# A three-stage decoder layer: weight loads behind the first stacks, and a product of weights one step later

**Profiler page.** One profiled execution on the slowest core, in us unless ns is written; L12 is line 12 of the kernel. 1 busy time (PEld: TensorE's weight loads), 2 busy tenths in 40 slices (PEclk: granted clock), 3 DMA queues, 4 the chain that ended last, 5 costly groups with the idle time before them and its releaser, 6 DMA issues.

```text
span 675.4 us, 17480 instructions
## 1 busy us (share of the span) xinstructions
PE 643.5 (95%) x6141; PEld 463.0 (69%) x6141; DVE 501.2 (74%) x1820; ACT 346.8 (51%) x788; POOL 274.6 (41%) x492
## 2 busy tenths in 40 slices
PE   7798899999999999999999999999999999979785
PEld 5446677777777777777777777777777776657453
DVE  4647587878788787888778787878878787866462
ACT  2134546465554647565464647465564646526431
POOL 3133536344344535434344535434343634404311
PEclk9899999999999999999999999999999999979998
DMA  8851616152351616053251616143161614300000
GB/s 265 239 159 54 182 40 196 37 167 80 98 154 47 171 55 194 32 147 102 74 166 46 181 54 183 43 133 116 54 180 40 191 45 134 95 16 11 8 16 16
DMA packets 46880, 71.28 MB, mean 106 GB/s; under 512 B 3760, under 2 KB 39280, under 8 KB 43760
## 3 DMA queue, kind: packets, MB, share of 16 engines
q1 hardware_dynamic: 46832, 70.67, 35.1%
HBM read 41.30 MB, written 29.36 MB: 105 GB/s over the span
## 4 chain that ended last, share of the span: by engine, by line
PE 83%; DVE 7%; ACT 3%; DMA 2%; issue 2%; POOL 2%; SPq 0%; ACTq 0%; POOLq 0%; DVEq 0%
PE acc L876 8%; PE misc L876 8%; PE misc L882 7%; PE acc L1136 5%; PE acc L1083 4%; PE col_ps L1108 4%; PE misc L1160 4%; PE row_ps L943 4%; PE row_ps L876 3%; PE col_ps L1056 2%; PE row_ps L1116 2%; PE row_ps L965 2%; PE misc L890 2%; PE acc L1141 2%; PE misc L1014 2%
## 5 line engine op out<-in xcount | busy, mean ns | idle before, releaser
L437 POOL TENSOR_TENSOR rstd<-vare,minus_half 128x2 f32<-128x2 f32 (+1 forms) x48 | 38.7, 805 | 181.3 <-DVE nmean L647 140.6
L430 POOL TENSOR_TENSOR parts<-rest,parts 128x512 bf16<-128x512 f32 x32 | 38.0, 1190 | 154.6 <-ACT parts L494 154.6
L720 DVE CUSTOM_DVE_ANT_0 unused<-row_ps,CST 128x256 f32<-128x256 f32 x256 | 92.7, 420 | 8.2 <-issue 7.8
L422 POOL TENSOR_SCALAR_AFFINE_SELECT PT<-PT 128x512 f32<-128x512 f32 x128 | 81.7, 639 | 0.0
L588 ACT ACTIVATE PT<-col_ps 128x512 f32<-128x512 f32 x128 | 69.7, 602 | 22.8 <-PE col_ps L1110 22.8
L876 PE MATMUL acc<-XT,W 128*128 128x256 f32 x256 | 72.8, 393 | 0.3 <-DMA XT<-in_xT 0.3
L753 DVE RECIPROCAL rsum<-acc 128x128 f32<-128x128 f32 (+1 forms) x64 | 36.9, 615 | 31.5 <-PE acc L1083 31.4
L710 DVE TENSOR_REDUCE nmax<-row_ps 128x4 f32<-128x512 f32 x64 | 43.7, 685 | 12.1 <-PE row_ps L938 10.7
L943 PE MATMUL row_ps<-K,Q 96*128 96x256 bf16 x256 | 50.7, 280 | 1.8 <-DVE nmax L720 1.0
L876 PEld LDWEIGHTS acc<-XT,W 128*128 128x128 f32 x256 | 43.1, 190 | 13.3 <-issue 8.6
L588 ACT ACTIVATE PT<-row_ps 128x512 f32<-128x512 f32 x64 | 38.1, 595 | 24.1 <-PE row_ps L1116 24.1
(11 more groups left out here) (167 smaller groups left out, 1719.7 us busy)
## 6 DMA issues: line engine op xcount, KB each, us to landing
stacks_dram<-parts SPq DMA_DIRECT2D x32, 384.0 KB, 4.1
Q<-stacks_dram SPq DMA_DIRECT2D x16, 768.0 KB, 5.7
K<-stacks_dram SPq DMA_DIRECT2D x16, 768.0 KB, 5.3
stacks_dram<-parts SPq DMA_DIRECT2D x32, 256.0 KB, 3.8
XT<-in_xT SPq DMA_DIRECT2D x16, 256.0 KB, 5.6
stacks_dram<-parts SPq DMA_DIRECT2D x32, 128.0 KB, 4.1
XR<-in_x SPq DMA_DIRECT2D x16, 256.0 KB, 2.5
CT<-in_ctxT SPq DMA_DIRECT2D x16, 256.0 KB, 5.5
```

The lines of the kernel that those rows point to most:

```text
L422: nc.gpsimd.affine_select(p, p, [[0, 4], [1, P]], ALU.is_ge, fill_zero, base=0, channel_multiplier=-1).then_inc(select1, 1)
L430: nc.gpsimd.tensor_tensor(parts[:, i, 2, :, :].rearrange("p m t -> p (m t)"), rest[:, i, :], parts[:, i, 1, :, :].rearrange("p m t -> p (m ...
L437: nc.gpsimd.tensor_tensor(rstd[:, i:i + norms, :], vare[:, i:i + norms, :], minus_half[:, 0:2 * norms].rearrange("p (n q) -> p n q", q=2), ...
L720: last = nc.vector.tensor_tensor_reduce(unused[:, h, :], row_ps[:, (j + 1) % 2, u * S:u * S + S], mask_last[:], -1.0, 3.0e38, ALU.add, ALU ...
```

**Starting point.**

| what | value |
|---|---|
| median of 3 runs | 676.83 us (675.75 to 677.42) |
| the profiled execution, its span | 677.16 us, 675.4 us |
| TensorE matmul busy | 643.5 us, 95% of the span |
| VectorE, ScalarE, GpSimd busy | 501.2, 346.8, 274.6 us |
| granted TensorE clock, whole span | 0.987 of full speed |
| DMA moved | 71.28 MB, mean 106 GB/s |

**Reference program.**

```python
x = _layernorm(x + _L0_attn_ref(x, w_qkv, w_out))              # A: 16 heads, window 128, prefix 16
x = _layernorm(x + _L0_xattn_ref(x, ctx, ctx, wq, bq, wk, bk, wv, bv, 1))   # B: one head, causal
x = _layernorm(x + _L0_ffn_ref(x, ...))                        # C: nested attention, 8 heads
# in B:
qp = q @ wq.T + bq
kp = k @ wk.T + bk
weights = qp @ kp.T / 16     # causal softmax, then the product with vp
```

**Change tried.** The loads of the weights of stages A and B (all but the projections' own) go into a function that is called after the first K stack has been issued; the loads of stage C's weights move to the end of step 1. In step 0 the parts of Q and K are written in another order, high parts first. `fold2` is cut into four pieces that stand behind the score products 8 to 11 of step 1; the widened bias that it needs is made by GpSimd in step 1 and no longer by VectorE; ScalarE takes the result before the exponentials of step 1. The engines wait for both sets of weights at step 2.

```diff
             load(CST[:], consts, consts_in)
-            load_weights(((W1o, w1_oT), (W2k, w2_k), (W2q, w2_q), (W2v, w2_vT)), weights_in)
-            load(B2[:], b2, weights_in)
-            load(B2v[:], bv2.partition_broadcast(P), weights_in)
+            def load_weights2():
+                load(B2[:], b2, weights_in)
+                load_weights(((W2q, w2_q), (W2k, w2_k), (W1o, w1_oT), (W2v, w2_vT)), weights_in)
+                load(B2v[:], bv2.partition_broadcast(P), weights_in)
...
                     bounce_out(0, 0, high1, count(2 * p + 1), q_out1)
+                    if fixed(t) and t == 0:
+                        bounce_out(1, 0, high1, 2, k_out1)
+                        bounce_out(0, 1, mid1, 1, q_out1)
+                        next_input()
+                        bounce_out(1, 1, mid1, 2, k_out1)
+                        bounce_out(0, 2, low1, 1, q_out1)
+                        bounce_out(1, 2, low1, 2, k_out1)
                         stack(Q1[:, odd], 0, q_out1)
...
                     stack(K1[:, odd], 1, k_out1)
...
                 if fixed(t) and t == 0:
+                    load_weights2()
+                if early(t):
                     load_weights3()
...
+                if early(t):
+                    pool.wait_ge(weights_in, 16 * 6)
+                    nc.gpsimd.tensor_copy(bk_wide[:], B2[:, 1, :].unsqueeze(2).broadcast_to([P, 2, P]))\
+                        .then_inc(bias_ready2, 1)
...
                         copy_V1(t, odd)
+                    if early(t) and k == 0:
+                        fold2()
...
-                nc.vector.tensor_copy(bk_wide[:], B2[:, 1, :].unsqueeze(2).broadcast_to([P, 2, P])).then_inc(const_ready, 1)
...
                 if early(t):
-                    pe.wait_ge(fold_ready2, 3)
-                    keep_busy(6, "c1")
+                    keep_busy(12, "c1")
...
                 for j in range(N_SC1):
                     if on("A", t):
                         A2_scores(t, j, q1, k1)
...
+                    if early(t) and j >= 8:
+                        fold2(j - 8)
...
+                if early(t):
+                    pe.wait_ge(fold_ready2, 3)
                 if on("A", t):
                     A4(t, 0)
-                if fixed(t) and t == 0:
-                    fold2()
```

More of the change, by code:

```diff
@@ L206, in build @@
         rowsums2 = sem("rowsums2")
-        folded2, fold_ready2 = sem("folded2"), sem("fold_ready2")
+        folded2, fold_ready2, bias_ready2 = (sem(n) for n in ("folded2", "fold_ready2", "bias_ready2"))
         max3, msplit3, mcopy3, norm3, ln3 = (
@@ L294, in wait_weights @@
         def wait_weights(eng, t):
-            if fixed(t) and t == 1:
+            if fixed(t) and t == 2:
                 eng.wait_ge(weights_in, 16 * 6)
-            if fixed(t) and t == 2:
                 eng.wait_ge(weights3_in, 16 * 10)
@@ L374, in run @@
                     bounce_out(0, 0, high1, count(2 * p + 1), q_out1)
-                    bounce_out(0, 1, mid1, count(2 * p + 1), q_out1)
-                    bounce_out(0, 2, low1, count(2 * p + 1), q_out1)
-                    if not fixed(t) or t > 0:
-                        stack(Q1[:, odd], 0, q_out1)
-                    bounce_out(1, 0, high1, count(2 * p + 2), k_out1)
-                    if fixed(t) and t == 0:
[L381 to L384, removed]
-                        stack(Q1[:, odd], 0, q_out1)
-                    elif not fixed(t) or t + 1 < NB:
-                        next_input()
+                    if fixed(t) and t == 0:
[5 more added lines that the diff above has]
+                        bounce_out(1, 2, low1, 2, k_out1)
+                        stack(Q1[:, odd], 0, q_out1)
+                    else:
+                        bounce_out(0, 1, mid1, count(2 * p + 1), q_out1)
+                        bounce_out(0, 2, low1, count(2 * p + 1), q_out1)
+                        stack(Q1[:, odd], 0, q_out1)
+                        bounce_out(1, 0, high1, count(2 * p + 2), k_out1)
+                        bounce_out(1, 1, mid1, count(2 * p + 2), k_out1)
+                        bounce_out(1, 2, low1, count(2 * p + 2), k_out1)
+                        if not fixed(t) or t + 1 < NB:
+                            next_input()
                     stack(K1[:, odd], 1, k_out1)
@@ L1171, in C4, with fold2 @@
                 mm(bank[:, D:D + P], OT3[:, 0, P:S], W3o[:, 0, 0:P], start=True, stop=True).then_inc(attn3, 1)
[L1173 to L1179, removed]
+            def fold2(i):
                 wide, thin = BANKS["m0"], BANKS["m1"]
-                for m in range(2):
+                if i < 2:
+                    if i == 0:
+                        pe.wait_ge(weights_in, 16 * 6)
                     for k in range(2):
-                        mm(wide[:, m * D:m * D + D], W2q[:, k, m * P:m * P + P], W2k[:, k, :], start=(k == 0), stop=(k == 1))
-                for k in range(2):
-                    mm(thin[:, 0:D], bk_wide[:, k, :], W2q[:, k, :], start=(k == 0), stop=(k == 1))
+                        mm(wide[:, i * D:i * D + D], W2q[:, k, i * P:i * P + P], W2k[:, k, :], start=(k == 0), stop=(k == 1))
+                    return
+                if i == 2:
+                    pe.wait_ge(bias_ready2, 1)
+                    pe.wait_ge(v1_ready, 2)
+                    for k in range(2):
+                        mm(thin[:, 0:D], bk_wide[:, k, :], W2q[:, k, :], start=(k == 0), stop=(k == 1))
+                    return
                 for m in range(2):
@@ L1216, in run @@
                             projection(i, first=True)
-                    pe.wait_ge(const_ready, 11)
+                    pe.wait_ge(const_ready, 10)
                     pe.wait_ge(pool_ready, 8)
```

**After the run.** The kernel now needs 0.51% more time.

The change is slower: 680.78 us median (678.89 to 686.15, 13 runs) against 677.27 us (675.75 to 678.95, 13 runs) for the kernel before in the same sessions. The ratio is 1.0051, 95% interval 1.0035 to 1.0068, so about 3.5 us. The profiled execution took 680.33 us, its span is 678.5 us, 3.1 us over the span before.

A forecast was written before the change was run, and what follows sets the result against it. Bound by transfers until the first score product. 676.8 us, less 1.7 for the earlier K stack, plus 3.1 for the product among the scores, less 0.4 for filled gaps, gives 677.8 us, range 675.0 to 680.6 us.

The forecast's parts named there:

- this mechanism and its place: Product of the weights, between the last four score products and the turn of the maxima, delays all that follows.
- the product's term: From score 8 to the turn of the maxima: 7.6 us with the product in it, 3.1 us more than before.
- gaps that the product fills: TensorE's short gaps among scores 8 to 11, where VectorE paces: 0.4 us taken off the sum.
- The forecast of that stretch: Scores 8 to 11 with the product: pieces at the lower clock, then at full clock, 7.6 us against 4.5 us.
- a product at full clock: Faster case, between the last scores: the clock stays high through the product, which then costs 2.1 us.
- The gain of the loads: Ahead of the first score product: 1.18 MB moved, 3.6 us as a bound, about half expected; K lands 1.7 us earlier.
- The reason given for the read: First K stack: moved loads follow it as the third stage's weights did, so its 8.06 us stay.
- the start of the sum: The kernel's time before the change, taken as 676.8 us, to which the forecast's terms were added.
- the third stage's weights would be there by the third step: Loads moved to the end of step 1: they land later, but were expected by the third step, at no cost.

**Why the prediction was wrong.**

The main cause of the loss is the product of the weights, moved from the shadow of the transfers into the score products of the second step, where it met TensorE's lower clock (a quarter of it took 1.91 us instead of 1.03). Moved alone, with all loads as before, it makes the kernel slower by 0.62% (interval 0.35 to 0.90%); with the product left out and the rest of the change kept, the ratio to the kernel before is 1.0012 (0.9996 to 1.0029).

- The prediction (677.8 us, at most 680.6, against a measured 680.78) named this mechanism and its place rightly, and also that nothing behind the turn of the maxima takes a delay back: the turn came 3.05 us late, the span grew by 3.1 us. It put 0.33 on the outcome that came, slower by over 0.3%.
- The step that failed is the size of the product's term. It was put at 3.1 us, less 0.4 us for gaps that the product fills: 2.7 us. From the K stack's landing to the turn the kernel took 10.11 us before and 14.50 us after, so the price was 4.39 us.
- Of that, 3.70 us lie between the start of score 8, counted from 0, and the turn (30.82 to 35.25 us before, 30.17 to 38.30 us after), where 3.1 us were forecast. The forecast let only one quarter of the product run at the lower clock and gave the second 0.9 us; the second quarter was slow as well, and score 10 began 1.71 us after it started. The third took 1.19 us, near the 1.03 us of full speed.
- The gaps were counted twice. The forecast of that stretch, 7.6 us, is a sum of work without gaps, and the 4.5 us that it was compared with hold the gaps of the kernel before; so the difference of 3.1 us had them in it, and another 0.4 us off had no ground.
- The remaining 0.69 us are a cost that the sum lacked: the first eight scores took 6.37 us from the landing on instead of 5.68. With the product gone from TensorE's early work, its wait for the K stack grew from 1.70 to 4.37 us, and the clock fell among the first four scores instead of at the seventh. With 16 filler matmuls in that wait the first scores stayed at full speed. With the product left out, the whole stretch to the turn still took 11.29 us, 1.18 us over the kernel before. The Trainium skill, page "TensorE: Matmul & The Clock Gate", section "HAM oscillation — how this bites in real kernels", tells of bursts that start at the lower clock after a wait for a transfer. The trace without the product agrees: after a wait of 4.81 us its first recorded score took 0.63 us. In the change, after 4.37 us, the first score still took 0.39 us, and the clock fell about 1.2 us later.
- Product and clock cost much only together. With filler matmuls in the wait and between the scores, the same stretch took 11.30 us with the product in it, 1.19 us over the kernel before; the prediction had put 2.1 us for a product at full clock. So the product at full clock cost 1.19 us, the lower clock without the product 1.18 us, and both together 4.39 us.
- The gain of the loads was forecast as 1.7 us, with the K stack's read staying at 8.06 us. The read took 8.11 us and the stack was in 1.34 us earlier, 0.36 us less than forecast. The reason given for the read, the loads that follow the stack, is at most a part of it: the second step's K stack took 5.4 us without such loads and 5.7 us in the change with them. With the product left out no gain was left in the time. How much earlier the stack lands in the median stays open: with the loads as before it was in at 25.14 us in one execution and at 24.02 us in another, with the changed loads between 23.4 and 24.8 us in all but one.
- These sizes make up the difference in the traces: 1.0 us was forecast (2.7 less 1.7), 3.05 us came (4.39 less 1.34). Another 0.5 us of the miss is the start of the sum: it began at 676.8 us, and the kernel before took 677.27 us over 13 runs.
- That the third stage's weights would be there by the third step held for the change, but barely. Awaiting them only where they are used changed nothing (ratio 1.0070). With the fillers, which made the product short, TensorE stood idle for 3.20 us at that wait; the 2.5 us gained at the turn were gone early in step 2 (50.93 us for 51.01), and the ratio was 1.0069. With the fillers and the later wait it was 1.0017. So a second gate of almost the same height stood behind the first, and the prediction did not see how near.

**What to carry to other kernels.**

Work that runs while the kernel waits for transfers can be free where it stands, as the 4.06 us of the product were; moved behind the wait, it joins the chain, and the work behind the wait may run slower without it, as the scores did here. Before moving it, price it at the clock that the rows of its new place show, and add what a longer wait does to the clock of the work already there. And look for the next gate: here a shorter product gained nothing until the wait for loads behind it was moved to the first use.

**What the runs showed of the hardware.**

With 16 filler matmuls in the wait for the first K stack, TensorE's clock stayed up for the first scores only. It fell at 29.0 us, among scores with gaps of at most 0.34 us between them; with one more filler matmul behind each of four scores the granted clock stayed at 1.00 up to the turn. What was left of the wait ahead of the scores was nearly the same in both (1.06 and 1.10 us), so here the gaps between the scores lowered the clock and not a wait for a transfer.

The first K stack's read took 8.11 us with other weight loads issued right behind it, and 8.06 us before with the third stage's behind it; in the chain of the change, the K stack of a later step, which has no such loads behind it, took 5.40 us:

```profile
79.69 5.40 DMA K<-stacks_dram
```

The loads behind it are at most a part of the difference. The second step's K stack took 5.4 us from issue to landing in the kernel before, with no loads behind it, and 5.7 us in the change, with the third stage's loads right behind it; in the five experiments with that order it took 5.7 to 6.8 us. Ahead of the first K stack the Q stack, as large, is still in flight; in the change it is issued 0.38 us earlier, in the second step 7.7 us earlier. That this makes the rest was not tried.
